# Transformer layer with dense experts: gates of all tiles at once, biases as bf16 matmuls, and the expert bias beside the expert tiles

### Which function is being tuned?

```python
def _L0_attn_ref(query, Wq, Wk, Wv, Wp, bp):
    ...
    scale = 1.0 / jnp.sqrt(jnp.asarray(E, query.dtype))
    q = jnp.einsum('bnd,hde->bhne', query, Wq) * scale
    k = jnp.einsum('bmd,hde->bhme', query, Wk)
    v = jnp.einsum('bmd,hde->bhme', query, Wv)
    attn = jax.nn.softmax(jnp.einsum('bhne,bhme->bhnm', q, k), axis=-1)
    out = jnp.einsum('bhnm,bhme->bnhe', attn, v)
    out = jnp.swapaxes(out, -1, -2).reshape(B, N, E * H)
    return jnp.dot(out, Wp) + bp

def _L0_ffn_ref(inputs, gate_w, gate_b, expert_w, expert_b):
    ...
    gate_logits = jax.nn.softmax(x @ gate_w + gate_b, axis=-1)
    selected = (gate_logits >= THRESHOLD).astype(x.dtype)      # THRESHOLD = 0.1
    weights = gate_logits * selected
    wsum = jnp.sum(weights, axis=-1, keepdims=True)
    weights = weights / jnp.where(wsum == 0, jnp.ones_like(wsum), wsum)
    for e in range(E):
        out = out + weights[:, e:e + 1] * (x @ expert_w[e] + expert_b[e])
    ...

x = x + _L0_attn_ref(_layernorm(x), ...)    # x: (4, 4096, 1024) float32, 16 heads of 64
x = x + _L0_ffn_ref(_layernorm(x), ...)     # 8 experts, all of them dense
```

### Which lines change?

- The projection bias is no longer spread over 128 partitions in float32 and added by VectorE. It is split into two bf16 parts at the kernel's start (rows 0 and 32 of `bpk`, zero elsewhere), and two matmuls with a matrix of ones add it in PSUM, in the group of the projection. The memset of the ones column of `vb[0]` moves behind that.
- The normalised tile `ln2` has two buffers.
- The gates' products of all tiles stand side by side in `psM`. The softmax, the threshold and the normalisation are done once, for 16 tiles together, behind the rounds; the exponential has one call.
- The gates are split into bf16 parts (`s128`: columns 0, 32 and 64 of a tile), turned by one bf16 matmul with an identity beside the expert tiles of task 1, and multiplied with the bf16 parts of the expert bias (`bek`), one half of the columns beside each of the tasks 2 and 3.
- The rounds end after 18 instead of 20, and the expert tiles from the third on follow them.

Left out of the diff: names of semaphores.

```diff
@@ -69,8 +69,11 @@
         s_all = sb("s_all", [128, NT * NE])
-        gsc = sb("gsc", [128, 6 * NE + 8])
-        sTb = sb("sTb", [8, 128])
+        gex = sb("gex", [128, NT * NE])
+        gkp = sb("gkp", [128, NT * NE])
+        gsm = sb("gsm", [128, 4 * NT])
+        onesk = sb("onesk", [128, 128], BF16)
+        identb = sb("identb", [128, 128], BF16)
         base = (nc.sbuf_base + 63) // 64 * 64
@@ -108,12 +111,17 @@
         acc = at("acc", 0, [128, NT * D])
-        bpr = at("bpr", 64 * K1, [128, D])
+        bp32 = at("bp32", 24 * K1, [128, D])
+        bph = at("bph", 28 * K1, [128, D], BF16)
+        bpk = at("bpk", 200 * K1, [128, D], BF16)
         weh = [at("weh0", 70 * K1, [128, DC * TB], BF16), at("weh1", 168 * K1, [128, DC * TB], BF16)]
         wel = [at("wel0", 78 * K1, [128, DC * TB], BF16), at("wel1", 176 * K1, [128, DC * TB], BF16)]
         est = [at("est%d" % i, 86 * K1 + 2 * K1 * i, [128, TB]) for i in range(NEST)]
-        ln2 = at("ln2", 94 * K1, [128, D])
-        besb = at("besb", 98 * K1, [NE, D])
+        ln2 = [at("ln2%d" % i, 94 * K1 + 4 * K1 * i, [128, D]) for i in range(2)]
+        be32 = at("be32", 184 * K1, [128, D])
+        bek = at("bek", 188 * K1, [128, D], BF16)
+        s128 = at("s128", 190 * K1, [128, NT * 128], BF16)
+        sT = at("sT", 194 * K1, [128, NT * 128], BF16)
         xh2 = at("xh2", 104 * K1, [128, DC * QH], BF16)
...
@@ -237,6 +246,8 @@
             e.dma_start(gbr[:, :], gb[:, :].broadcast_to([128, NE])).then_inc(dC, 16)
+            for r in (0, 32):
+                e.dma_start(bp32[r:r + 1, :], bp[:, :]).then_inc(dBp, 16)
             x_tile(2)
@@ -280,6 +291,7 @@
                         stored(g0 - 1)
+                        e.wait_ge(vBp, 1)
                         first_pair(tb - 1, dP0)
@@ -325,7 +337,6 @@
             e.wait_ge(tP, NS)
-            e.dma_start(bpr[:, :], bp[:, :].broadcast_to([128, D])).then_inc(dBp, 16)
             for t in range(8, NT):
@@ -338,10 +349,11 @@
                 expert_chunk(0, c)
-            e.wait_ge(vO, NB)
-            e.dma_start(besb[:, :], be[:, :]).then_inc(dBe, 16)
             for c in range(NEST, DC):
                 expert_chunk(0, c)
+            e.wait_ge(tPj, NT)
+            for r in (0, 32, 64):
+                e.dma_start(be32[r:r + NE, :], be[:, :]).then_inc(dBe, 16)
             for ti in range(1, NTASK):
@@ -444,8 +456,10 @@
                 e.wait_ge(vP, n + 1)
+                if n == 0:
+                    e.wait_ge(vOn, 1)
                 if c == 0 and B == NQB:
-                    e.wait_ge(vOn, 1)
+                    e.wait_ge(vOn, 2)
                 for t, s, bank, col in regions():
@@ -499,8 +513,11 @@
                         ws = slice(p * D + h * TB, p * D + (h + 1) * TB)
-                        r = mm3(ps[:, h * TB:(h + 1) * TB], oh[:, os], ol[:, os], wph[:, ws], wpl[:, ws],
-                                p == 0, p == NP - 1)
+                        mm3(ps[:, h * TB:(h + 1) * TB], oh[:, os], ol[:, os], wph[:, ws], wpl[:, ws],
+                            p == 0, False)
+                for h in range(2):
+                    r = e.matmul(ps[:, h * TB:(h + 1) * TB], onesk[:, :], bpk[:, h * TB:(h + 1) * TB],
+                                 start=False, stop=True)
                 r.then_inc(tPj, 1)
@@ -513,38 +530,38 @@
                         c = h * 4 + j
-                        r = e.transpose(psX[:, c * 128:(c + 1) * 128], ln2[:, c * 128:(c + 1) * 128], ident[:, :])
+                        r = e.transpose(psX[:, c * 128:(c + 1) * 128], ln2[t % 2][:, c * 128:(c + 1) * 128],
+                                        ident[:, :])
                     r.then_inc(tTr, 1)
 
             def gate(t):
                 e.wait_ge(vLo, 2 * (NLN + t + 1))
-                if t >= 1:
-                    e.wait_ge(vZ, t)
-                if t >= 2:
-                    e.wait_ge(aSc, t - 1)
-                else:
+                if t == 0:
                     e.wait_ge(vV, NB)
                 for c in range(DC):
                     xs = slice(c * QH + t * 128, c * QH + (t + 1) * 128)
-                    r = mm3(psM[:, 0:NE], xh2[:, xs], xl2[:, xs], gwh[:, c * NE:(c + 1) * NE],
+                    r = mm3(psM[:, t * NE:(t + 1) * NE], xh2[:, xs], xl2[:, xs], gwh[:, c * NE:(c + 1) * NE],
                             gwl[:, c * NE:(c + 1) * NE], c == 0, c == DC - 1)
                 r.then_inc(tGm, 1)
 
             def gates_turned(t):
 
-                e.wait_ge(vS, t + 1)
-                e.wait_ge(vZ, min(t + 2, NT))
-                e.transpose(psM[0:NE, 128:256], s_all[:, t * NE:(t + 1) * NE], ident[:, :]).then_inc(tSt, 1)
-
-            def expert_bias(t, h):
-                if h == 0:
-                    e.wait_ge(aSc, t + 1)
-                    e.wait_ge(dBe, 16)
-                if 2 * t + h > 0:
-                    e.wait_ge(vBe, 2 * t + h)
+                if t == 0:
+                    e.wait_ge(vSh, 1)
+                    e.wait_ge(vO, NB)
+                if t >= 2:
+                    e.wait_ge(aSc, t - 1)
+                e.matmul((psM, psE)[t % 2][:, 128:256], s128[:, t * 128:(t + 1) * 128],
+                         identb[:, :], start=True, stop=True).then_inc(tSt, 1)
+
+            def expert_bias(h, t):
+                n = h * NT + t
+                if n == 0:
+                    e.wait_ge(aSc, NT)
+                    e.wait_ge(vBk, 2)
                 else:
-                    e.wait_ge(vO, NB)
-                e.matmul(psE[:, :], sTb[0:NE, :], besb[0:NE, h * TB:(h + 1) * TB],
+                    e.wait_ge(vBe, n)
+                e.matmul(psE[:, :], sT[:, t * 128:(t + 1) * 128], bek[:, h * TB:(h + 1) * TB],
                          start=True, stop=True).then_inc(tBe, 1)
@@ -554,7 +571,7 @@
                 else:
-                    e.wait_ge(vX, NT)
+                    e.wait_ge(vX, NT - 1 + n // 2)
                 if t == 0:
@@ -565,22 +582,22 @@
 
-            for i in range(NT + 4):
+            for i in range(NT + 2):
                 if i < NT:
                     project_out(i)
                 else:
                     expert_tile(0, i - NT)
-                if 4 <= i:
-                    gates_turned(i - 4)
-                    expert_bias(i - 4, 0)
                 if 1 <= i <= NT:
                     transposes2(i - 1)
-                if 4 <= i:
-                    expert_bias(i - 4, 1)
-                if 2 <= i <= NT + 1:
+                if i >= 2:
                     gate(i - 2)
-            for n in range(4, NTASK * NT):
-                expert_tile(n // NT, n % NT)
+            for n in range(2, NTASK * NT):
+                ti, t = divmod(n, NT)
+                expert_tile(ti, t)
+                if ti == 1:
+                    gates_turned(t)
+                elif ti in (2, 3):
+                    expert_bias(ti - 2, t)
 
@@ -606,6 +623,10 @@
             a.copy(gwh[:, :], gstg[:, :]).then_inc(aW, 1)
+            a.wait_ge(dBp, 32)
+            for r in (0, 32):
+                a.copy(bph[r:r + 1, :], bp32[r:r + 1, :]).then_inc(aBp, 1)
+            a.copy(identb[:, :], ident[:, :]).then_inc(aBp, 1)
             for tb in range(NTB):
@@ -675,16 +696,20 @@
 
-            def gate_exp(t):
-                a.wait_ge(vNm, t + 1)
-                a.activation(gsc[:, NE:2 * NE], gsc[:, 0:NE], AF.Exp,
-                             bias=gsc[:, 6 * NE:6 * NE + 1], scale=1.0).then_inc(aGe, 1)
+            def gate_exp():
+                a.wait_ge(vZ, 1)
+                a.activation(gex[:, :], gkp[:, :], AF.Exp).then_inc(aGe, 1)
 
             def gates_out(t):
                 a.wait_ge(tSt, t + 1)
-                if t >= 1:
-                    a.wait_ge(tBe, 2 * t)
-                a.copy(sTb[0:NE, :], psM[0:NE, 128:256]).then_inc(aSc, 1)
+                a.copy(sT[:, t * 128:(t + 1) * 128],
+                       (psM, psE)[t % 2][:, 128:256]).then_inc(aSc, 1)
+
+            def bias_upper():
+                a.wait_ge(dBe, 48)
+                a.wait_ge(vBk, 1)
+                for r in (0, 32, 64):
+                    a.copy(bek[r:r + NE, :], be32[r:r + NE, :]).then_inc(aBe, 1)
 
@@ -699,18 +724,22 @@
 
-            for i in range(NT + 4):
+            for i in range(NT + 1):
                 if i < NT:
                     root(NLN + i)
-                if 4 <= i:
-                    gates_out(i - 4)
-                if 1 <= i <= NT:
+                if i >= 1:
                     upper2(i - 1)
-                if 2 <= i <= NT + 1:
-                    gate_exp(i - 2)
                 if i < DC:
                     expert_weight(0, i)
-            for ti in range(1, NTASK):
+            gate_exp()
+            bias_upper()
+            for c in range(DC):
+                expert_weight(1, c)
+            for t in range(NT):
+                gates_out(t)
+                if t < DC:
+                    expert_weight(2, t)
+            for ti in range(3, NTASK):
                 for c in range(DC):
```

(150 more changed lines are left out.)

### Where does the old version spend its time?

One profiled execution on the slowest core, in us unless ns is written; L12 is line 12 of the kernel. 1 busy time (PEld: TensorE's weight loads), 2 busy tenths in 40 slices (PEclk: granted clock), 3 DMA queues, 4 the chain that ended last, 5 costly groups with the idle time before them and its releaser, 6 DMA issues.

```text
span 4291.4 us, 81896 instructions; the slowest of 8 cores (4281.8 to 4291.4 us)
## 1 busy us (share of the span) xinstructions
PE 4040.3 (94%) x34256; PEld 2153.9 (50%) x34256; DVE 1974.5 (46%) x2429; ACT 1431.6 (33%) x1655; POOL 0.2 (0%) x4
## 2 busy tenths in 40 slices
PE   4799999998999999999999997778999999999999
PEld 2344444445666666666666663333444444444444
DVE  4222222316888888888888874333112112212211
ACT  2111111116777777777777752111000000000000
POOL 0000000000000000000000000000000000000000
PEclk9899999999999999999999998667999999999999
DMA  3322222212011010101010110000001000100011
GB/s 111 93 74 72 65 72 72 81 59 60 7 49 48 12 51 12 56 12 51 12 46 9 44 52 19 5 1 18 23 21 32 28 20 27 32 20 23 30 45 52
DMA packets 121368, 173.70 MB, mean 40 GB/s; under 512 B 16936, under 2 KB 84648, under 8 KB 120112
## 3 DMA queue, kind: packets, MB, share of 16 engines
q1 hardware_dynamic: 121008, 168.46, 13.0%
HBM read 118.10 MB, written 50.33 MB: 39 GB/s over the span
## 4 chain that ended last, share of the span: by engine, by line
PE 88%; DVE 3%; issue 2%; DMA 2%; ACT 2%; DVEq 2%; SPq 0%; ACTq 0%
PE psS L435 15%; PE psP L365 12%; PE psP L367 12%; PE psP L366 12%; PE psO L457 11%; PE psG L365 6%; PE psG L366 6%; PE psG L367 6%; PE psO L459 5%; PE psE L547 1%; DVE pl L793 1%; ACT pb L636 1%; DMA wst<-wv 1%; DVEq L807 1%; DMA wst<-wq 1%
## 5 line engine op out<-in xcount | busy, mean ns | idle before, releaser
L793 DVE TENSOR_TENSOR pl<-pb 128x1024 bf16<-128x1024 f32 x1024 | 1212.4, 1221 | 285.6 <-ACT pb L636 285.2
L636 ACT ACTIVATE pb<-psS,negs 128x1024 f32<-128x1024 f32 x1024 | 1091.6, 1112 | 435.4 <-PE psS L435 435.4
L457 PEld LDWEIGHTS psO<-vb,pb 128*128 128x128 bf16 x8192 | 719.3, 97 | 252.0 <-issue 247.5
L457 PE MATMUL psO<-vb,pb 128*128 128x129 bf16 x8192 | 802.7, 221 | 39.7 <-DVE pl L793 36.8
L459 PE MATMUL psO<-vb,pl 128*128 128x65 bf16 x8192 | 781.8, 192 | 0.0
L365 PE MATMUL psP<-weh,xh 128*128 128x512 bf16 x2048 | 780.7, 381 | 0.0
L366 PE MATMUL psP<-wel,xh 128*128 128x512 bf16 x2048 | 780.1, 381 | 0.0
L367 PE MATMUL psP<-weh,xl 128*128 128x512 bf16 x2048 | 779.9, 381 | 0.0
L435 PE MATMUL psS<-qb,kb 64*128 64x512 bf16 x6144 | 764.3, 379 | 13.3 <-DMA qb<-Qd 9.1
L459 PEld LDWEIGHTS psO<-vb,pl 128*128 128x128 bf16 x8192 | 726.6, 98 | 0.4
L910 DVE SCALAR_TENSOR_TENSOR acc<-psP,s_all,acc 128x512 f32<-128x512 f32 x256 | 192.2, 751 | 1064.4 <-PE psP L367 1064.4
(11 more groups left out here) (94 smaller groups left out, 2466.9 us busy)
## 6 DMA issues: line engine op xcount, KB each, us to landing
est<-we SPq DMA_DIRECT2D x128, 256.0 KB, 2.6
xst<-xin SPq DMA_DIRECT2D x32, 512.0 KB, 4.6
Kd<-ost SPq DMA_DIRECT2D x64, 256.0 KB, 2.5
Vd<-ost SPq DMA_DIRECT2D x64, 256.0 KB, 2.3
kb<-Kd SPq DMA_DIRECT2D x7, 2048.0 KB, 10.5
vb<-Vd SPq DMA_DIRECT2D x7, 2048.0 KB, 19.6
Qd<-ost SPq DMA_DIRECT2D x32, 256.0 KB, 2.5
qb<-Qd SPq DMA_DIRECT2D x32, 256.0 KB, 3.0
```

What stands on the lines that cost most here:

```text
L457: e.matmul(psO[bank][:, col:col + 129], ph(b, s, t), v[:, o:o + 129], start=(c == 0 and col == 0), stop=False)
L636: a.activation(pb[n % 4].bitcast(F32)[:, :], psS[n % 2][:, :], AF.Exp, bias=negs[:, 0:1], scale=0.125).then_inc(aE, 1)
L793: v.tensor_tensor(pl[b][:, :], pb[b].bitcast(F32)[:, :], pb[b][:, 1:2048:2], ALU.subtract).then_inc(vP, 1)
```

### What were the times without the change?

| quantity | value |
|---|---|
| time, median of 3 runs | 4295.39 us |
| profiled execution: time | 4292.93 us |
| profiled execution: span, slowest core (8 cores: 4281.8 to 4291.4) | 4291.4 us |
| mean granted TensorE clock, core 1 | 0.967 |
| busy: TensorE / weight load / VectorE / ScalarE | 4040.3 / 2153.9 / 1974.5 / 1431.6 us |
| first projecting matmul into psP starts | 2558.0 us |
| addition of the fourth expert tile starts | 2988.07 us |
| addition of the last expert tile starts | 4288.25 us |
| chain that ended last: share of TensorE / VectorE | 88% / 3% |

### Faster or slower?

The kernel now needs 4.6% less time.

The changed kernel takes 0.9537 of the time before, 95% interval 0.9516 to 0.9557. The profiled execution is the one of 4096.24 us, with a span of 4094.7 us against 4291.4.

A forecast was written before the change was run, and what follows sets the result against it. TensorE, running in order, was held up by expert-bias waits in each round. Rounds of 12.3 us and four expert tiles give 217 against 430 us; less added costs, net about 201 saved: 4095 us, between 4080 and 4122.

The forecast's parts named there:

- the prediction's rival: Beside the expert tiles, waits move rather than vanish: 150 us of stalls plus low clock, 4300 us; slower 0.01, within 2% 0.04.
- 12.3 us for a round: Rounds behind the attention: 11.24 us without the bias, plus two bias matmuls of 0.43, plus the gate's 0.6.
- hold at 1.00: TensorE's clock should hold since no gap is left; sagging at each round's start would return some 60 us: 4155 us.
- the second buffer: Normalised tile in the rounds: two buffers remove VectorE's wait for the transposes; no separate size given.
- The gate's single chain: Behind the rounds: some 6 us, fitting into the two expert tiles ready meanwhile, 10.3 us.
- a saving of 213 us: First projecting matmul to fourth expert tile: sixteen rounds 196 us plus four expert tiles 20.7, 217 against 430.
- the terms behind it: 32 bias matmuls add 6.9 us, 16 turnings about 1, splitting the projection bias at the start 2 to 3.
- the 201: Whole kernel: net saving of about 201 us after the added costs, giving 4095 us.

### Why was the prediction right, and where its sum was off?

**The main cause** is that the expert bias left the rounds behind the attention. Moved alone, with its float32 form and everything else of the kernel before, it took the kernel from 4293.53 to 4127.45 us (4131.51 in a second run); the whole change reaches 4094.62. TensorE's two waits for the bias, 97.4 us in the trace before, are 0 in the trace after, and a round went from 27.3 to 12.27 us. The waits did not move along with the bias, as the prediction's rival had it: beside the expert tiles of the changed kernel TensorE has no wait at all (2785 to 4095 us).

**The 15.0 us that a round lost**, by the runs:

| part of a round | us | from |
|---|---|---|
| TensorE idle before the two halves of the bias | 7.45 | trace before: 5.48 + 1.97 |
| low clock in the rest of the round | 5.5 | gaps filled with matmuls: 27.3 to 21.84 |
| float32 bias and turning themselves, at the full clock | 2.5 | the rest: two halves of 1.09, the turning 0.3 |
| the projection bias, now two matmuls on TensorE | -0.4 | 2 times 0.216 |

The prediction named the first two: it read 11.24 us from the early rounds, in which no bias stood and the clock was full, added the gate and the projection bias, and forecast 12.3 us for a round. That step held to 0.03 us. It is worth noticing what made it safe: a round without the suspect already stood in the trace before, so little had to be modelled.

**The clock was an effect, not a cause of its own.** The prediction expected it to hold at 1.00 once no gap was left, and it does. That this is the gaps' doing was shown by the kernel that kept every wait and filled it: granted clock 1.00 instead of 0.69, and some 63 us gained by adding work. The kernel in which only a copy on ScalarE was moved, with TensorE's work as before, points the same way: 4.76 us of gaps in a round instead of 7.45, and a clock of 0.83. In the kernel before, matmuls of 512 columns started 0.427 us apart behind the gaps and 0.216 us later in the round, the two levels of 1.2 and 2.4 GHz:

```profile
2880.73 0.63 PE L367 MATMUL psP<-wph,ol 128*128 128x512 bf16 x1
2881.16 0.63 PE L365 MATMUL psP<-wph,oh 128*128 128x512 bf16 x1
...
2885.63 0.38 PE L367 MATMUL psP<-wph,ol 128*128 128x512 bf16 x1
2885.84 0.38 PE L365 MATMUL psP<-wph,oh 128*128 128x512 bf16 x1
```

The Trainium skill, "TensorE: Matmul & The Clock Gate", section "Wait — 56ns, not 53.3ns?", gives 426.7 and 215.7 ns for the same two levels; this trace agrees. Its section "HAM oscillation — how this bites in real kernels" describes a loop in which waits between groups of matmuls (there for a DMA) lower the clock for the matmuls behind them; the run with the filled waits agrees, by 5.5 us a round.

**What the prediction gave to the second buffer was wrong, though it cost the sum nothing.** It said that the two buffers of the normalised tile remove VectorE's wait for the transposes. That wait (74.3 us before) went with the bias: the transposes had been late because the first half of the bias stood ahead of them in TensorE's order. With one buffer again the changed kernel took 4093.48 us, no more than with two. In the kernel before, the buffer may have had a share in the second wait, by delaying the normalisation and the addition behind it; that was not tried alone.

**The gate's single chain was rated rightly as harmless.** About 6 us were expected to hide behind expert tiles that are ready; it took 5.7 us, and by the fourth tile VectorE waited for TensorE again. What it replaces was hidden before, and would have shown only now: in the kernel with the bias moved alone, with gates tile by tile, VectorE needed 13.66 us for a round in which it also split expert weights, TensorE only 11.84, and TensorE waited for VectorE at the transposes and the gate, 6.6 us in all. So taking work off VectorE protects the gain rather than making it. The projection bias, moved to TensorE, took 1.22 us a round off it too; the two were not tried apart.

**The sum had two slips.** It forecast a saving of 213 us up to the first expert tiles: 430 us before against 217 after. But the 430 us ended with the fifth expert tile and the 217 with the fourth; with five on both sides the saving is 208 us, and 205.9 were measured. And the terms behind it (6.9 and about 1 us for the bias and the turning beside the expert tiles, 2 to 3 us at the start) leave 202 to 203 of the 213 us, not the 201 that the prediction went on with. Those terms held: 7.9 us forecast beside the expert tiles, 7.8 measured; 2 to 3 us at the start, 1.4 measured. With both slips put right the forecast would have been a saving of 197 to 198 us, that is about 4098 us. The two profiled executions differ by 196.7 us (4292.93 and 4096.24). The saving of 201 us was 4.3 us too large by this pair, and the 4295.39 us from which it was taken lie 2.5 us above the profiled execution's time. The two offset each other in part, so that it is partly luck that 4095 us lies within 1.3 us of both measured times.

**The rest of the change.** The profiled executions of the kernel with the bias moved alone and of the whole change differ by 35.3 us in span. 30.8 of them lie behind the fifth expert tile, and that is the bias in bf16: beside the expert tiles the two float32 halves of a tile and its turning cost 2.42 us (two expert tiles with these between them took 12.78 us, without them 10.36), and their bf16 forms 0.49, which is 30.9 us for 16 tiles. 1.3 us lie ahead of the first projecting matmul and 3.2 in the rounds and the first expert tiles: there the changed kernel pays 6.9 us for the projection bias (32 times 0.216) and saves the 6.6 us of waiting for VectorE. Some 3.5 us more that it saves there were not taken apart.

### What carries over to other kernels?

Look in a pipeline for the operation that waits within its own round (here a product of what the round has just handed to two other engines), and put it where the next work does not stand behind it; adding the same bias beside later matmuls made 97 us of waits vanish. Price a TensorE gap with the slow matmuls behind it: here 7.45 us of idling in a round cost 5.5 us more by the low clock. And before shortening a chain, read the in-order neighbours of its members: a copy behind another tile's square root made the longest wait, yet of the 4.72 us that swapping the two alone took from it 2.03 us went to the next wait.

### What did the runs show of the hardware?

Adding 384 matmuls to a kernel made it about 63 us faster, because they kept TensorE's granted clock at 1.00 instead of 0.69 through gaps of 5.48 and 1.97 us. Changing between exponential and square root cost ScalarE a table load of 1.283 us each time, 28 of them in the stage before; the Trainium skill, "ScalarE: Activation LUTs", section "What ACT_TABLE_LOAD costs", has 1283 ns for the load, and this trace agrees.
